# Splitting the VectorE adds of a two-layer sign convolution by PSUM bank, and reading scalars straight from PSUM

### Which function is being tuned?

```python
def conv(x, kernel):                     # both layers
    xq = ste_sign(x)                     # +1 where x >= 0, else -1
    kq = ste_sign(kernel)
    return conv_general_dilated(xq, kq, strides (1, 1), 'SAME', feature_group_count=C)

def _gn(v, G=32, eps=1e-5):
    g = v.reshape(B_, H_, W_, G, C_ // G)
    m = jnp.mean(g, axis=(1, 2, 4), keepdims=True)
    s = jnp.var(g, axis=(1, 2, 4), keepdims=True)
    return ((g - m) / jnp.sqrt(s + eps)).reshape(v.shape)

x = x + conv(_gn(x), L0_conv_kernel)
x = x + conv(_gn(x), L1_conv_kernel)
```

### What was edited?

Adds, conv1 and conv0 are cut into four parts of two channels (one PSUM bank) in place of two halves of four. `conv1_ready` and `added` count four to a pair; the signs of layer 1 stay in two halves. In the regular loop conv0 of pair p + 2 waits, part by part, for the add of the same part of pair p. The means now lie in the last bank of the slot (channel 6), not the first. The signs of layer 1 take their mean straight from PSUM; the copy L416 now takes only the two layer-0 means, no longer exists for the last two pairs, and VectorE no longer waits for its end.

```diff
@@ -60,6 +60,8 @@
 HALVES = 2
 HALF = GROUP // HALVES
 BANK_CHANNELS = 512 // SLOT_PITCH
+MEANS_CHANNEL = GROUP - BANK_CHANNELS
+PARTS = tuple(range(c, c + BANK_CHANNELS) for c in range(0, GROUP, BANK_CHANNELS))
 LEAD = 4
 PLACE_PAIR, STORE_ROWS_PAIR, LOAD_BANDS_PAIR = 0, 1, 3
 WARM_UP = (34, 9, 5, 5, 7)
@@ -96,7 +98,7 @@
         signs = [sb(f"signs{layer}", [H + 1, RING, GROUP, PAIR, W + 2], BF16) for layer in range(LAYERS)]
         unread = [sb(f"unread{layer}", [H, RING, GROUP, W], BF16) for layer in range(LAYERS)]
         pair_sums = sb("pair_sums", [H, SUMS, 2 * PAIR], F32)
-        means = sb("means", [H, SLOTS, 2 * PAIR], F32)
+        means = sb("means", [H, SLOTS, PAIR], F32)
         conv_sums = sb("conv_sums", [H, SUMS, PAIR], F32)
         compared = sb("compared", [H, GROUP, W], BF16)
         steep = sb("steep", [H, GROUP, W], BF16)
@@ -157,20 +159,25 @@
             return slots[0:H, i // PAIR % SLOTS, :, j * W:(j + 1) * W]
 
         def means1_and_carried(p):
-            return slots[0:H, p % SLOTS, 0, MEAN1_AT:MEANS0_AT + PAIR]
+            return slots[0:H, p % SLOTS, MEANS_CHANNEL, MEAN1_AT:MEANS0_AT + PAIR]
 
         def means1(p):
-            return slots[0:H, p % SLOTS, 0, MEAN1_AT:MEANS0_AT]
+            return slots[0:H, p % SLOTS, MEANS_CHANNEL, MEAN1_AT:MEANS0_AT]
+
+        def carried(p):
+            return slots[0:H, p % SLOTS, MEANS_CHANNEL, MEANS0_AT:MEANS0_AT + PAIR]
 
         def minus_mean1(i):
-            return means[:, i // PAIR % SLOTS, i % PAIR:i % PAIR + 1]
+
+            at = MEAN1_AT + i % PAIR
+            return slots[0:H, i // PAIR % SLOTS, MEANS_CHANNEL, at:at + 1]
 
         def own_mean0(i):
 
             return slots[0:H, i // PAIR, i % PAIR * BANK_CHANNELS, MEANS0_AT:MEANS0_AT + 1]
 
         def minus_mean0(i):
-            at = PAIR + i % PAIR
+            at = i % PAIR
             return means[:, i // PAIR % SLOTS, at:at + 1]
 
         def image_sums(p):
@@ -243,10 +250,10 @@
             for p in range(PAIRS):
                 if halved(p):
                     for half in range(HALVES):
-                        sp.wait_ge(added, HALVES * p + half + 1)
+                        sp.wait_ge(added, len(PARTS) * p + len(PARTS) // HALVES * (half + 1))
                         store(p, channels_of(half))
                 else:
-                    sp.wait_ge(added, HALVES * (p + 1))
+                    sp.wait_ge(added, len(PARTS) * (p + 1))
                     store(p, slice(0, GROUP))
                 if p + FETCHED < PAIRS:
                     load(p + FETCHED)
@@ -257,7 +264,7 @@
                     sp.wait_ge(rows_stored, DMA * (g + 1))
                     if g >= BAND_RING:
 
-                        sp.wait_ge(conv1_ready, HALVES * GROUP_PAIRS * (g - 1))
+                        sp.wait_ge(conv1_ready, len(PARTS) * GROUP_PAIRS * (g - 1))
                     load_bands(sp, g, 0, REGION - 1, bands_loaded[g])
                     load_sums(sp, g)
             for b in range(BUFFERS):
@@ -413,23 +420,21 @@
             def take_means(p):
                 dve.wait_ge(means_ready, p + 1)
                 if p + SLOTS < PAIRS:
-                    nc.vector.tensor_copy(means[:, p % SLOTS, :], means1_and_carried(p)).then_inc(means_taken, 1)
-                else:
-                    nc.vector.tensor_copy(means[:, p % SLOTS, 0:PAIR], means1(p)).then_inc(means_taken, 1)
+                    nc.vector.tensor_copy(means[:, p % SLOTS, :], carried(p)).then_inc(means_taken, 1)
 
             def bit1(p, half):
                 if p >= RING:
 
-                    dve.wait_ge(conv1_ready, HALVES * (p - RING + 1))
+                    dve.wait_ge(conv1_ready, len(PARTS) * (p - RING + 1))
                 channels = channels_of(half)
                 for i in range(p * PAIR, (p + 1) * PAIR):
                     nc.vector.scalar_tensor_tensor(sign_of(1, i, channels), slot_of(i)[:, channels, :], minus_mean1(i),
                                                    item(i)[:, channels, :], ALU.subtract, ALU.is_le).then_inc(sign1_ready, 1)
 
-            def add(p, half):
-
-                dve.wait_ge(conv1_ready, HALVES * p + half + 1)
-                channels = channels_of(half)
+            def add(p, part):
+
+                dve.wait_ge(conv1_ready, len(PARTS) * p + part + 1)
+                channels = slice(PARTS[part].start, PARTS[part].stop)
                 where = pair(p)[:, channels, :, :]
                 taken = slots[0:H, p % SLOTS, channels, 0:PAIR * W].rearrange("h c (j w) -> h c j w", j=PAIR)
                 nc.vector.tensor_tensor(where, where, taken, ALU.subtract).then_inc(added, 1)
@@ -438,13 +443,14 @@
                 sign0(i)
             for p in range(PAIRS):
                 take_means(p)
-                dve.wait_ge(means_taken, p + 1)
                 for half in range(HALVES):
                     bit1(p, half)
+                kept = len(PARTS) // HALVES
                 if p == PAIRS - 1:
-                    add(p - 1, HALVES - 1)
-                for half in range(HALVES - 1 if p == PAIRS - 2 else HALVES):
-                    add(p, half)
+                    for part in range(len(PARTS) - kept, len(PARTS)):
+                        add(p - 1, part)
+                for part in range(len(PARTS) - kept if p == PAIRS - 2 else len(PARTS)):
+                    add(p, part)
                 g = p // GROUP_PAIRS + 1
                 if g < GROUPS and p % GROUP_PAIRS == PLACE_PAIR:
                     dve.wait_ge(row_taps_signed, 2)
@@ -484,22 +490,25 @@
                 nc.tensor.matmul(where, averager[:, :], what,
                                  start=False, stop=True, skip_group_check=True).then_inc(means_ready, 1)
 
-            def conv(layer, p, half, channels=None):
+            def conv(layer, p, part):
                 g = p // GROUP_PAIRS
-                channels = channels or range(half * HALF, (half + 1) * HALF)
+                channels = PARTS[part]
                 if layer == 1:
-                    pe.wait_ge(sign1_ready, (HALVES * p + half + 1) * PAIR)
+                    if channels.start % HALF == 0:
+                        pe.wait_ge(sign1_ready, (HALVES * p + channels.start // HALF + 1) * PAIR)
                 elif p < SLOTS:
-                    pe.wait_ge(first_sign0_ready, (p + 1) * PAIR)
+                    if part == 0:
+                        pe.wait_ge(first_sign0_ready, (p + 1) * PAIR)
                 else:
-                    pe.wait_ge(sign0_ready, (p - SLOTS + 1) * PAIR)
-
-                    pe.wait_ge(added, HALVES * (p - SLOTS) + half + 1)
-                if p == 0 and half == 0:
+                    if part == 0:
+                        pe.wait_ge(sign0_ready, (p - SLOTS + 1) * PAIR)
+
+                    pe.wait_ge(added, len(PARTS) * (p - SLOTS) + part + 1)
+                if p == 0 and part == 0:
                     pe.wait_ge(constants_set, CONSTANTS)
                     if layer == 1:
                         pe.wait_ge(layer1_loaded, H // COPIES * DMA)
-                if layer == 0 and p % GROUP_PAIRS == 0 and half == 0:
+                if layer == 0 and p % GROUP_PAIRS == 0 and part == 0:
                     pe.wait_ge(bands_loaded[g], (H // COPIES + LAYERS) * DMA)
                 for c in channels:
                     for dx in range(TAPS):
@@ -509,6 +518,8 @@
                             signs[layer][:, p % RING, c, :, dx:dx + W],
                             start=(layer == 0 and c % BANK_CHANNELS == 0 and dx == 0),
                             stop=(layer == 1 and dx == TAPS - 1), skip_group_check=True)
+                        if layer == 0 and c == BANK_CHANNELS - 1 and dx == TAPS - 1 and p >= SLOTS:
+                            bring_means(p - SLOTS + 1)
                 if layer == 1:
                     last.then_inc(conv1_ready, 1)
                 elif channels.stop == GROUP:
@@ -521,29 +532,27 @@
             warm_up(WARM_UP[1])
             bring_own_mean0(1)
             warm_up(WARM_UP[2])
-            conv(0, 0, 0)
-            conv(0, 0, 1)
+            for part in range(len(PARTS)):
+                conv(0, 0, part)
             bring_own_mean0(2)
             bring_own_mean0(3)
             warm_up(WARM_UP[3])
-            conv(0, 1, 0)
-            conv(0, 1, 1)
+            for part in range(len(PARTS)):
+                conv(0, 1, part)
             keep_warm(1, WARM_UP[4])
             bring_means(0)
             for p in range(PAIRS):
-                conv(1, p, 0)
-                conv(1, p, 1)
-                if p + SLOTS < PAIRS:
-                    conv(0, p + SLOTS, 0, range(0, BANK_CHANNELS))
-                if p + 1 < PAIRS:
+                for part in range(len(PARTS)):
+                    conv(1, p, part)
+                if p + SLOTS >= PAIRS and p + 1 < PAIRS:
                     bring_means(p + 1)
                 if p == PAIRS - 2:
 
-                    pe.wait_ge(added, HALVES * p + 1)
```

(5 more changed lines are left out.)

### Where does the old version spend its time?

How to read it: one execution, slowest core, us unless ns; L and a number is a source line. 1 busy time by engine, 2 the same in 40 slices (tenths; PEclk the granted TensorE clock), 3 DMA queues, 4 the chain that set the end, 5 groups by cost and what they waited for, 6 DMA issues and landing times.

```text
span 204.7 us, 5374 instructions; the slowest of 8 cores (201.1 to 204.7 us)
## 1 busy us (share of the span) xinstructions
PE 182.6 (89%) x1672; PEld 154.8 (76%) x1672; DVE 159.3 (78%) x252; ACT 153.1 (75%) x288; POOL 96.6 (47%) x136
## 2 busy tenths in 40 slices
PE   6999489999999998999999989999999999999960
PEld 2457378788888887788888878888888888888840
DVE  5322258799888888888888889988888888888791
ACT  2253499988888988888888888888899888555300
POOL 3500145555555555555555555555555555555000
PEclk9999969999999999999999999999999999999996
DMA  4948999999999999998999999999999954444536
GB/s 68 276 104 215 297 294 317 313 292 324 274 327 322 314 315 314 310 319 264 258 344 369 347 318 298 305 328 268 330 335 316 328 208 160 160 157 157 162 108 206
DMA packets 9749, 54.87 MB, mean 268 GB/s; under 512 B 1630, under 2 KB 1630, under 8 KB 9722
## 3 DMA queue, kind: packets, MB, share of 16 engines
q1 hardware_dynamic: 9458, 54.23, 84.9%
q10 hardware_dynamic: 264, 0.31, 0.8%
HBM read 28.19 MB, written 26.31 MB: 266 GB/s over the span
## 4 chain that ended last, share of the span: by engine, by line
PE 53%; DVE 19%; issue 9%; DMA 8%; ACT 3%; SPq 2%; DVEq 1%; ACTq 0%; POOL 0%; POOLq 0%
PE slots L507 52%; DVE pairs L435 15%; DMA pairs<-x 5%; DMA taps<-k 3%; DVE signs L426 2%; PE slots L484 2%; SPq L203 1%; ACT unread L326 1%; ACT unread L338 1%; SPq L209 1%; DVEq L87 1%; ACT compared L347 1%; DVE rows L194 0%; DVEq L431 0%; DVE sum_rows L396 0%
## 5 line engine op out<-in xcount | busy, mean ns | idle before, releaser
L507 PE MATMUL slots<-signs,bands 113*128 113x224 bf16 x1536 | 165.2, 260 | 12.9 <-DVE signs L426 5.0
L507 PEld LDWEIGHTS slots<-signs,bands 113*128 113x128 fp8e4 x1536 | 142.7, 99 | 31.7 <-issue 28.0
L426 DVE SCALAR_TENSOR_TENSOR signs<-slots,means,pairs 112x448 bf16<-112x448 f32 x128 | 78.8, 680 | 5.8 <-DVE means L416 4.9
L435 DVE TENSOR_TENSOR pairs<-pairs,slots 112x896 f32<-112x896 f32 x64 | 69.4, 1087 | 17.3 <-PE slots L507 14.6
L338 ACT ACTIVATE unread<-slots 112x896 bf16<-112x896 f32 x64 | 58.0, 912 | 19.1 <-PE slots L507 19.1
L326 ACT ACTIVATE unread<-pairs 112x896 bf16<-112x896 f32 x64 | 60.1, 946 | 11.3 <-DMA pairs<-x 9.5
L305 POOL TENSOR_SCALAR steep<-pairs,means 112x896 bf16<-112x896 f32 x30 | 30.3, 1011 | 53.9 <-DVE means L416 53.9
L347 ACT ACTIVATE compared<-pairs,means 112x896 bf16<-112x896 f32 x30 | 31.2, 1041 | 7.7 <-DVE means L416 6.6
L286 POOL TENSOR_SCALAR signs<-steep 112x896 bf16<-112x896 bf16 x30 | 28.4, 948 | 4.6 <-POOL steep L305 4.6
L286 POOL TENSOR_SCALAR signs<-compared 112x896 bf16<-112x896 bf16 x30 | 28.5, 951 | 2.5 <-ACT compared L347 2.5
L294 POOL TENSOR_TENSOR pair_sums<-pair_sums,conv_sums 112x2 f32<-112x2 f32 x32 | 6.2, 195 | 31.9 <-ACT unread L338 31.9
(11 more groups left out here) (25 smaller groups left out, 13.1 us busy)
## 6 DMA issues: line engine op xcount, KB each, us to landing
pairs<-x SPq DMA_DIRECT2D x32, 784.0 KB, 9.5
out<-pairs SPq DMA_DIRECT2D x30, 784.0 KB, 6.8
bands<-band_rows SPq DMA_DIRECT2D x12, 148.7 KB
out<-pairs SPq DMA_DIRECT2D x4, 392.0 KB, 3.2
band_rows<-rows SPq DMA_DIRECT2D x4, 152.2 KB
bands<-band_rows ACTq DMA_DIRECT2D x4, 74.6 KB
bands<-band_rows SPq DMA_DIRECT2D x4, 74.2 KB
bands<-sum_rows SPq DMA_DIRECT2D x8, 2.6 KB
```

Of the source, the lines that this page charges most:

```text
L426: nc.vector.scalar_tensor_tensor(sign_of(1, i, channels), slot_of(i)[:, channels, :], minus_mean1(i), item(i)[:, channels, :], ALU.subtrac ...
L435: nc.vector.tensor_tensor(where, where, taken, ALU.subtract).then_inc(added, 1)
L507: last = nc.tensor.matmul(slots[:, p % SLOTS, c, 0:PAIR * W], bands[:, g % BAND_RING, at:at + M], signs[layer][:, p % RING, c, :, dx:dx + ...
```

### How long did it take before?

| what | value |
| --- | --- |
| time, median of 3 runs | 206.28 us (205.82 to 206.85) |
| time of the profiled execution | 206.22 us |
| span of its slowest core (core 4) | 204.7 us |
| spans of all cores | 201.1 to 204.7 us |
| busy TensorE, VectorE, ScalarE, GpSimd | 89%, 78%, 75%, 47% of the span |
| granted TensorE clock, mean of core 4 | 0.982 |
| DMA, mean over the span | 268 GB/s |
| load of a pair, issue to landing, median | 9.5 us |
| store of a pair, issue to landing, median | 6.8 us |

### Faster or slower?

Change in run time: -2.9%.

| what | before | after |
| --- | --- | --- |
| time, median | 206.56 us (205.82 to 207.78, 4 runs) | 201.70 us (199.10 to 205.39, 4 runs) |
| profiled execution | 206.22 us | 199.10 us |
| span of its slowest core (core 4 in both) | 204.7 us | 197.3 us |
| spans of all cores | 201.1 to 204.7 us | 192.9 to 197.3 us |
| load of a pair, issue to landing | 9.5 us | 13.0 us |

The ratio of after to before is 0.9708, with a 95% interval of 0.9638 to 0.9778: the kernel is 2.9% faster. Two of the four runs of after fell in a slower state of the chip; the ratio leaves them out and rests on the other two, 199.1 and 201.6 us.

What follows compares the result with a forecast made beforehand. The prediction took a loop through TensorE and VectorE to bound the regular stretch: 5.13 us a pair against 5.39, 0.26 less over some 28 pairs, is 7.3 us. 206.28 - 7.3 = 199.0 us, range 195.8 to 203.8 us.

Steps and rivals of the forecast that it cites:

- these three waits: Regular loop: VectorE's 0.39 us for conv1, TensorE's 0.26 us for the first add and the signs' 0.17 us for the copy go.
- The narrow adds: VectorE, regular pair: four 448-wide adds cost about as much as four 448-wide signs, 2.4 to 2.5 us against 2.27.
- The turn of 5.13 us: Regular pair: means loop 5.05 us, VectorE's work 5.07 us, with hand-overs 5.13 us, 0.26 less than 5.39.
- Loads are issued eight pairs ahead, which should hide most of a shortfall: Loads of pairs: this lead should hide most of the shortfall if the DMA engines can't give about 5% more than 312 GB/s.
- the doubt: DMA engines: share already 1.00 at 312 to 333 GB/s, while a 5.13 us turn wants about 5% more than 312.
- The other side: VectorE: PSUM mean lengthens each sign some 0.1 us, small adds cost 0.7 us each; 216 us. Slower by over 0.5%: 0.08.
- 5.8 us a pair: VectorE's need alone with longer signs and dear small adds: about 0.35 us more over 28 pairs, or 216 us.

### Why was the prediction right in its direction, and what it had wrong?

The prediction forecast 199.0 us (195.8 to 203.8) from 206.28; the median is 201.70 us, inside the range, with the ratio 0.9708 where 199.0 wants 0.965. The near hit is in part luck: it hides two errors that worked against each other.

**The main cause of the gain.** The change takes three waits out of the loop that binds TensorE and VectorE: VectorE's 0.39 us for the first half of conv1, TensorE's 0.26 us for the first wide add, and VectorE's 0.17 us for its own copy of the means. An undisturbed turn of the loop went from 5.38 to 4.85 us. With the means from PSUM alone it was 5.16 us, with the four parts alone 5.06 us, so both edits count, and the gains of 0.22 and 0.32 us add up to the 0.53 measured. The three waits lie on two engines, so the turn shortens by less than their sum of 0.82 us. The prediction named these three waits, and all three are gone from an undisturbed turn.

**The narrow adds were priced too high.** The prediction took four 448-wide adds at 2.4 to 2.5 us against 2.27 for two 896-wide ones. They took 2.28 us: splitting cost nothing. Two things were missed. First, the 2.27 us of the merged line held a wait. Taken apart, the timeline of the kernel before shows the two wide adds as

```profile
106.18 1.09 DVE L435 TENSOR_TENSOR pairs<-pairs,slots 112x896 f32<-112x896 f32 x1 [0.39 <-PE slots L507]
...
107.36 1.09 DVE L435 TENSOR_TENSOR pairs<-pairs,slots 112x896 f32<-112x896 f32 x1
```

The first ends at 107.27 and the second starts at 107.36, because conv1's second half ended only at 107.26. Second, neighbours overlap: one narrow add lasts 0.616 us, but four lie (2.28 - 0.616) / 3 = 0.555 us apart, closer than the signs at 0.60 us, whose price the prediction borrowed. The Trainium skill, "VectorE: DVE Perf Modes", section "The TRN2 errata — SBUF-src ops pay a fixed extra latency per instruction", gives (N + 151) / 0.96 ns for an fp32 `tensor_tensor` add; that is an estimate of 624 and 1091 ns for the two widths, and this trace, with 616 and 1087 ns and one operand in PSUM, agrees within 1.3% on the duration of one. Four such durations are 2.50 us, which the row of 2.28 us doesn't bear out for a series.

**The turn of 5.13 us was the term that was mis-sized.** The prediction added durations (0.16 + 2.46 + 2.45 = 5.07 us), took two of the three waits off a turn of 5.48 us, which was one of the longer ones, and compared with a mean of 5.39 us. From start to start VectorE needs 0.11 + 2.39 + 2.35 = 4.85 us. So the turn got 0.53 us shorter and not 0.26 us: over 27 turns 14 us, not 7. Which engine binds the new turn was not separated. VectorE shows no gap, and neither does TensorE (whose matmul ends are modelled), with 48 convolution matmuls in a row of 4.88 us.

**The step that failed is "Loads are issued eight pairs ahead, which should hide most of a shortfall".** Of the 14 us more than half was given back (a ratio of 0.9708 is 6.0 us), since the DMA engines became a second limit. One load and one store a pair are 1.61 MB: at a turn of 5.38 us that is 298 GB/s, and at 4.85 us it would be 331 GB/s. The bands, 0.61 MB to eight pairs, bring these to about 313 and 347 GB/s, by estimate. The kernel before moved 301 to 333 GB/s in its four stretches of 25 us from 50 to 150 us, on average 313; the kernel after moved 319 to 329 GB/s, short of 347 (these are rates moved, not a measured ceiling), and the landing time of a load rose from 9.5 to 13.0 us (core 4). The lead of eight pairs does cover most of the pairs: past 45 us ScalarE waited for them only 1.5 to 3.7 us on each core. The bands have no such lead. Their rows go to DRAM first, which took 13.6 us on the slowest core, and only then are the bands loaded, which took 9.3 us more, and that load is issued only one to two turns before its use: TensorE waited 3.0 us for them in one turn on the slowest core, and its clock then averaged 0.75 over the next, so that these two turns took 8.0 and 6.5 us. What shows the cause:

- Without the reloads of bands (1.84 MB less) the kernel after took 193.83 us, ratio 0.939 (0.929 to 0.950), which is 12.5 us below before and so nearly all of the 14; the same edit made to the kernel before was worth 0.4%, ratio 0.996 (0.992 to 1.000). So the limit is one that only the shorter turn meets.
- With one channel left out of 19 stores (1.91 MB less) and the bands untouched, the ratio was 0.946 (0.934 to 0.958): bytes of another kind do nearly as much.
- With the bands issued one pair earlier the ratio was 0.978, no better: ScalarE then waited 7.5 to 13.6 us for pairs past 45 us (1.5 to 3.7 us in the kernel after), in place of TensorE's 3 to 6 us for bands.

The prediction had the doubt itself right, but took the extra demand for 5% where the shorter turn asks for 11% (5.38 / 4.85), and weighed it too lightly. The Trainium skill, "DMA: Bandwidth & Descriptors", section "Specifications", gives a limit of about 358 GB/s of HBM bandwidth for a core (716 GB/s shared by two). Stretches of 25 us from 50 to 150 us stay under it on every core of both kernels, at 340 GB/s or less, and at 319 to 329 GB/s on core 4 of the kernel after, so over such stretches the traces don't contradict the figure; single slices of 5 us reach 382 GB/s.

**The other side.** Signs lengthened by 0.1 us each through the mean in PSUM, and adds of 0.7 us, did not come about: the means of the two were 683 ns (680 before) and 616 ns. Its 5.8 us a pair was also set against the turn of 5.48 us; against the 5.39 us that the forecast used it is 0.4 us more a pair, and 218 us in place of 216.

### What carries over to other kernels?

When two engines hand a buffer back and forth, try cutting the hand-over at the smallest piece that frees something (here a PSUM bank): for 448-wide adds it cost no time at all, and removing three waits of a fraction of a microsecond took 10% off the turn. Price a series of instructions from start to start, and open merged lines before using them, since they can hold a wait. Before counting a gain for all turns, divide the bytes of a turn by its new length and compare with the rate that the kernel has reached so far. Then look for the transfer with the least lead: here it was a small table once per group that took two transfers in series, and moving it one turn forward only passed the wait on.

### What did the runs show of the hardware?

- A DMA share of 1.00 is no sign of the limit: it stood at 295 GB/s as at 330 GB/s. The landing time of the median load differs more, over the eight cores: 7.9 to 9.3 us in the kernel before without reloads, 9.4 to 11.1 us before, 12.0 to 13.2 us after. It does not by itself show a loss either: without reloads the kernel after kept its pace at 10.3 to 13.2 us.
- One idle stretch of 3.0 us of TensorE was followed by a turn in which the granted clock averaged 0.75 and which took 6.46 us in place of 4.85. Early in the same kernel three shorter ones (0.26, 1.80 and 0.28 us within a turn of 7.27 us) were followed by a turn at 0.73 that took 6.42 us.
- A `scalar_tensor_tensor` with its per-partition scalar in PSUM lasted 683 ns against 680 ns with the scalar in SBUF, while waiting for the SBUF copy cost 0.23 us more from start to start.
